# Attention with sums over four key tiles: GpSimd adds pairs of pair sums before TensorE sums them

## The chip, the cores and the metric

The kernel runs on one core of a Trainium2 chip. Its time is the device time of one execution in microseconds (us). A core has five engines with instruction streams of their own, which meet through semaphores: TensorE (PE, matrix products; PEld is its loading of weights), VectorE (DVE), ScalarE (ACT), GpSimd (POOL) and SyncE (SP, which issues DMAs).

## What is computed

Two layers work on x of shape (2, 256, 64, 64), that is 2 batches of 4096 tokens with 256 channels. The first is a state-space layer with a convolution, the second attention and a mixture of 8 experts. The change is in the attention alone:

```
qkv = (x @ w_qkv.T) -> q, k, v of (B=2, H=8, N=4096, d=32)
attn = q @ k.T * C ** -0.5 - eye(N) * 1e9
attn = softmax(attn / temperature)
out  = (attn @ v) @ w_proj.T + b_proj
```

The softmax is built from three pieces: the maximum of each query's scores, the exponentials of the shifted scores, and their sum over all 4096 keys. The change is in how that sum is formed.

## The kernel before

`attention_layer` starts at line 1015 and has one block in which each engine has its stream. Heads are worked in pairs, 8 pairs of heads in all (`G`), and for each pair the queries in 8 chunks of 512 (`KC`). One chunk of one pair of heads is a **turn**: 64 turns, and the 8 turns of a pair of heads are written out in the loop body, so the loop runs 8 times. In the listing c is the chunk in the pass.

A turn goes over 32 key tiles of 128 keys (`NKT`), one per **step** k. In a step PE runs, in this order: the scores of key tile k+1 for both heads (line 1361) into one of two PSUM tiles `ps_s`; a unit of the running maxima (line 1335, tile `ps_m` with three banks), which belongs to a later turn; the values (line 1377), exponentials of tile k times v, added up in `ps_o`; a second unit of maxima; and in every odd step from 3 on one group of **sums** (line 1387). In steps 30 and 31 it also sums the last two key tiles alone (line 1393). At the start of a turn the values of tiles 0 and 1 both stand in step 1, since DVE first has to copy `ps_o` out (line 1261). Some steps hold extra small products that take a query's own key out (lines 1339 and 1365).

The other engines: ACT forms the exponentials of a key tile for both heads, 128 x 1024 (line 1234), into one of 8 slots of the tile `ex`. DVE takes the maxima of each unit out of PSUM (line 1244, 64 a turn) and copies the output tile (line 1261). POOL adds the exponentials of key tiles 2i and 2i+1 into slot i % 5 of the tile `es` (`add_pair`, line 1207), for the 15 **pairs** i = 0 to 14 of a turn (`PAIRS`); PE then multiplies this pair sum by a column of ones (`sums`), so that one group of products covers two key tiles. Between pair 9 and pair 10 POOL also runs `split_shift` (lines 1193 to 1199), seven small dependent steps of 128 x 8 that prepare the shift of the next turn; PE turns its result in step 25.

What orders the work: each engine works strictly in the order of its stream. `add_pair` waits for the two exponentials (`ex_ready`) and for the slot of `es` to be read by PE (`es_used`). ACT waits, before it refills a slot pair of `ex`, for the pair add that read it 8 key tiles earlier (`es_ready`) and for the values (`v_used`). `sums(turn, i)` waits for `es_ready`; pair i is summed in step 2i + 3. PE may put scores of tile k+1 out only when the exponential of tile k-1 is done.

Of the kernel before, what the change touches and what calls it, by code (L numbers as in the profile page):

```python
# [7 lines left out]
ALU = mybir.AluOpType  # L8
# [1006 lines left out]
def attention_layer(nc, sems, ctx, w, q_parts, k_parts, v_rows, scale_col, o_rows, sum_rows, shift_parts):  # L1015

    def sb(name, shape, dt=F32):
        return ctx.enter_context(nc.sbuf_tensor("at_" + name, shape, dt))

    def sem(name):  # L1020
        return sems.enter_context(nc.semaphore("at_" + name))
# [5 lines left out]
    KC = L // T  # L1027
    PAIRS = NKT // 2 - 1
    EX = 8
    ES = 5  # L1030
# [5 lines left out]
    BANKS = 3  # L1036
    SPLIT = 7
    EARLY = ES
    QH = T // 2
    QUARTERS = [slice(HD * n, HD * (n + 1)) for n in range(P // HD)]  # L1040
    GROUPS = [(qh, s, slice(HD * (2 * qh + s), HD * (2 * qh + s + 1))) for qh in range(2) for s in range(2)]
# [10 lines left out]
    mrow = sb("mrow", [P, 3, 2 * QT])  # L1052
# [6 lines left out]
    es = sb("es", [P, ES, 2, T])  # L1059
# [20 lines left out]
    ex_ready = sem("ex_ready")  # L1080
    v_used = sem("v_used")
    es_ready = sem("es_ready")
    es_used = sem("es_used")
    o_copied = sem("o_copied")
    o_stored = sem("o_stored")

    def slot_of(u):
        return u + (1 if u >= TURN_AT else 0)
# [7 lines left out]
    with nc.Block() as block:  # L1096
# [80 lines left out]
        @block.gpsimd  # L1177
        def _(pool):
            g = nc.gpsimd

            def split_shift(tau):

                count = [0]

                def step(ins):
                    count[0] += 1
                    ins.then_inc(split_steps, 1)
                    if count[0] < SPLIT:
                        pool.wait_ge(split_steps, SPLIT * (tau + 1) + count[0])

                pool.wait_ge(max_final, tau + 1)
                pool.wait_ge(parts_turned, tau + 1)
                step(g.tensor_tensor(mrow[:, 1], mrow[:, 0], unit[:], ALU.mult))
                step(g.tensor_tensor(mp16[:, 0], mrow[:, 1], none[:], ALU.add))
                step(g.tensor_tensor(mp[:, 0], mp16[:, 0], none[:], ALU.add))
                step(g.tensor_tensor(mrow[:, 2], mrow[:, 1], mp[:, 0], ALU.subtract))
                step(g.tensor_tensor(mp16[:, 1], mrow[:, 2], none[:], ALU.add))
                step(g.tensor_tensor(mp[:, 1], mp16[:, 1], none[:], ALU.add))
                step(g.tensor_tensor(mp[:, 2], mrow[:, 2], mp[:, 1], ALU.subtract))
                assert count[0] == SPLIT  # L1200

            def add_pair(turn, i):
                pair = turn * PAIRS + i
                pool.wait_ge(ex_ready, turn * NKT + (2 * i + 2))
                pool.wait_ge(es_used, pair + 1)
                e = 2 * i % EX
                g.tensor_tensor(es[:, i % ES], ex[:, e], ex[:, e + 1], ALU.add).then_inc(es_ready, 1)  # L1207

            g.memset(unit[:], -1.0 / SHIFT_UNIT)
            g.memset(none[:], 0.0)  # L1210
            g.memset(mp[:], 0.0).then_inc(split_steps, SPLIT)
            g.memset(es[:], 0.0).then_inc(es_ready, EARLY)
            pool.wait_ge(split_steps, SPLIT)
            pool.wait_ge(es_ready, EARLY)
            split_shift(0)
            with pool.Fori(0, G) as gi:
                for c in range(KC):
                    for i in range(PAIRS):
                        if i == (NKT - LEAD) // 2:
                            split_shift(gi * KC + c + 1)  # L1220
                        add_pair(gi * KC + c, i)

        @block.scalar
        def _(act):
# [11 lines left out]
        @block.vector  # L1236
        def _(dve):
            v = nc.vector

            def take_max(tau, par, u):  # L1240

                slot = slot_of(u)
                dve.wait_ge(max_scores, UNITS * tau + u + 1)
                v.tensor_reduce(mx[:, par, u // (2 * QT), u % (2 * QT):u % (2 * QT) + 1], ps_m[:, slot % BANKS], AX.X, ALU.max)\  # L1244
                    .then_inc(max_taken, 1)

            def copy_parts(tau):

                dve.wait_ge(parts_turned, tau + 1)
                if not isinstance(tau, int):  # L1250
                    dve.wait_ge(shift_stored, 48 * (tau - 1))
                v.tensor_copy(mpt[:], ps_m[0:3 * 2 * QT, TURN_AT % BANKS, 0:P]).then_inc(parts_copied, 1)

            def last_max(tau, par):
                dve.wait_ge(max_taken, UNITS * (tau + 1))
                v.tensor_reduce(mrow[:, 0], mx[:, par].rearrange("p k u -> p u k"), AX.X, ALU.max).then_inc(max_final, 1)

            def copy_out(turn):
                dve.wait_ge(v_used, EX + NKT * turn)
                dve.wait_ge(o_stored, 128 * turn)  # L1260
                v.tensor_copy(o_sb[:], ps_o[:]).then_inc(o_copied, 1)

            for j in range(QB):
                v.memset(q_st[j][3 * HD:QR], 0.0)
            v.memset(k_main[3 * HD:QR], SHIFT_UNIT).then_inc(set_up, 1)
            v.memset(ones[:], 1.0)
            v.memset(ps_o[:], 0.0)
            v.memset(mx[:], 0.0).then_inc(set_up, 1)
            dve.wait_ge(w_loaded, 16)
            v.tensor_copy(identb[:], ident[:]).then_inc(set_up, 1)  # L1270
            v.tensor_scalar(identm[:], ident[:], OWN_OUT, None, ALU.mult).then_inc(set_up, 1)  # L1271
            v.memset(ex[:], 0.0).then_inc(v_used, EX)
            v.memset(mrow[:], 0.0).then_inc(es_used, EARLY)
            dve.wait_ge(set_up, 4)
            dve.wait_ge(v_used, EX)
            dve.wait_ge(es_used, EARLY)
            for u in range(UNITS):
                if u == TURN_AT:
                    copy_parts(0)
                take_max(0, 0, u)  # L1280
            last_max(0, 0)
            for u in range(2 * LEAD):
                if u == TURN_AT:
                    copy_parts(1)
                take_max(1, 1, u)
            with dve.Fori(0, G) as g:
                for c in range(KC):
                    turn = g * KC + c
                    for k in range(NKT):
                        for m in range(2):  # L1290
                            u = 2 * (k + LEAD) + m
                            if u < UNITS:
                                take_max(turn + 1, (c + 1) % 2, u)
                            else:
                                if u - UNITS == TURN_AT:
                                    copy_parts(turn + 2)
                                if u == UNITS:
                                    dve.wait_ge(max_final, turn + 1)
                                take_max(turn + 2, c % 2, u - UNITS)
                            if u == UNITS - 1:  # L1300
                                last_max(turn + 1, (c + 1) % 2)
                            if k == 0 and m == 0:
                                copy_out(turn)
            copy_out(G * KC)

        @block.tensor
        def _(pe):
# [74 lines left out]

            def sums(turn, i):

                pe.wait_ge(es_ready, turn * PAIRS + (i + 1 + EARLY))
                for qh, s, rows in GROUPS:
                    ins = t.matmul(ps_o[rows, QH:T], ones[:], es[:, i % ES, s, qh * QH:(qh + 1) * QH],  # L1387
                                   start=False, stop=False, skip_group_check=True)
                ins.then_inc(es_used, 1)
# [19 lines left out]
            with pe.Fori(0, G) as g:  # L1409
                for c in range(KC):  # L1410
                    turn = g * KC + c
# [17 lines left out]
                    for k in range(NKT):  # L1429
                        for s in range(2):  # L1430
                            if k + 1 < NKT:
                                gen, uses, cd = ahead(0)
                                scores(turn * NKT + k + 1, gen, uses, cd, k + 1, s)
                            else:
                                gen, uses, cd = ahead(1)
                                scores(turn * NKT + NKT, gen, uses, cd, 0, s)
                        unit(k, 0)
                        if k > 1:
                            values(turn, g + 1, k)
                        unit(k, 1)  # L1440
                        if k == 1:
                            values(turn, g + 1, 0)
                            values(turn, g + 1, 1)
                        if k % 2 and k > 1:
                            sums(turn, (k - 3) // 2)
                        if k >= NKT - 2:
                            last_sums(k)

# [570 lines left out]
```

## Time and profile before

| | |
|---|---|
| median of 3 runs | 7310.07 us (7303.1 to 7311.94) |
| profiled execution | 7309.93 us |
| its span | 7307.7 us |
| PE busy | 6696.4 us, 92% |
| DVE busy | 5750.8 us, 79% |
| ACT busy | 4048.8 us, 55% |
| POOL busy | 3633.9 us, 50% |
| mean granted clock of PE | 0.955 |

The span is the time from the first to the last instruction. Busy is the time in which at least one instruction of an engine runs. The products of four quadrants run side by side, so the duration of one record (about 380 ns) is not what it costs; the distance from one group's start to the next one's is. The attention is the stretch from about 2600 to 5980 us.

### The profile page before, as it was taken

How to read it: one execution, taken by the hardware profiler on the slowest of the kernel's cores; microseconds unless marked ns; L12 is line 12 of the kernel's file. 1: busy time of each engine (PE TensorE's matmuls, PEld its weight loads, DVE VectorE, ACT ScalarE, POOL GpSimd, SP SyncE). 2: the span in 40 equal slices, each digit the busy share in tenths (PEclk: the TensorE clock that was granted, in tenths of full speed). 3: DMA queues.
4: the chain of work that ended last, by engine and by line, in shares of the span. 5: the costliest groups of instructions: out<-in, count | busy, mean ns of one | idle time of the engine just before them, and what ended most of it. 6: DMA issues, size and time to landing. Idle time of an engine off the chain costs nothing. (4 is left out here: it accounts for less than half of the span.)

```text
span 7307.7 us, 187918 instructions
## 1 busy us (share of the span) xinstructions
PE 6696.4 (92%) x70098; PEld 3621.6 (50%) x70098; DVE 5750.8 (79%) x8087; ACT 4048.8 (55%) x4504; POOL 3633.9 (50%) x1970
## 2 busy tenths in 40 slices
PE   5889888888888989999999999999999978999999
PEld 2333333333333446666665666666666653434443
DVE  5999999999994488888888888888888874444444
ACT  3555555555553436666666667676666653333333
POOL 1656566565660037677676767677776750000000
PEclk9989999899998979999999999999999988999999
DMA  2222222222224620101001010100001021211111
GB/s 89 82 75 78 76 77 82 75 77 76 78 81 134 189 63 11 38 11 32 17 17 31 9 40 9 40 9 24 24 16 33 11 73 59 78 52 58 73 52 67
DMA packets 186936, 403.95 MB, mean 55 GB/s; under 512 B 29827, under 2 KB 101855, under 8 KB 183530
## 3 DMA queue, kind: packets, MB, share of 16 engines
q1 hardware_dynamic: 186090, 392.56, 16.8%
q8 instruction: 545, 8.93, 0.5%
q14 instruction: 301, 2.47, 0.1%
HBM read 314.24 MB, written 78.21 MB: 54 GB/s over the span
## 5 line engine op out<-in xcount | busy, mean ns | idle before, releaser
L1244 DVE TENSOR_REDUCE at_mx<-at_ps_m 128x1 f32<-128x512 f32 x4184 | 2783.4, 690 | 520.3 <-PE at_ps_m L1335 436.8
L1234 ACT ACTIVATE at_ex<-at_ps_s,score_scale 128x1024 f32<-128x1024 f32 x2048 | 2276.2, 1114 | 1123.5 <-PE at_ps_s L1361 839.6
L1207 POOL TENSOR_TENSOR at_es<-at_ex 128x1024 f32<-128x1024 f32 x960 | 2280.7, 2378 | 935.8 <-ACT at_ex L1234 934.6
L1335 PE MATMUL at_ps_m<-at_k_max,at_q 96*32 96x512 f16 x16736 | 1803.8, 387 | 27.3 <-DVE at_identm L1271 17.3
L579 POOL TENSOR_TENSOR l_st<-l_st,l_bcb 128x1024 f32<-128x1024 f32 x512 | 1203.8, 2351 | 882.3 <-DVE l_last L480 565.5
L1361 PE MATMUL at_ps_s<-at_q,at_k_main 99*32 99x512 f16 x16392 | 1355.3, 382 | 23.7 <-issue 23.7
L1377 PE MATMUL at_ps_o<-at_ex,at_v 128*32 128x256 f32 x16384 | 1321.1, 381 | 13.5 <-issue 13.1
L502 DVE TENSOR_TENSOR_SCAN l_st<-l_dec,l_last,l_psd 128x512 f32<-128x512 f32 x1024 | 1248.7, 1258 | 1.9 <-ACT l_dec L387 1.7
L669 PE MATMUL l_psy<-l_st,l_ident 128*128 128x512 f32 x2064 | 1007.8, 637 | 227.5 <-POOL l_st L579 226.2
L669 PEld LDWEIGHTS l_psy<-l_st,l_ident 128*128 128x128 f32 x2064 | 409.7, 203 | 806.3 <-issue 490.1
L1335 PEld LDWEIGHTS at_ps_m<-at_k_max,at_q 96*32 96x32 f16 x16736 | 592.9, 96 | 372.2 <-DVE at_mx L1244 65.1
L387 ACT ACTIVATE l_dec<-l_dt,l_neg_a 128x512 f32<-128x512 f32 x1024 | 651.9, 713 | 195.1 <-DVE l_st L502 195.1
L1361 PEld LDWEIGHTS at_ps_s<-at_q,at_k_main 99*32 99x32 f16 x16392 | 586.4, 97 | 327.9 <-issue 50.9
L1377 PEld LDWEIGHTS at_ps_o<-at_ex,at_v 128*32 128x32 f32 x16384 | 587.1, 110 | 298.3 <-ACT at_ex L1234 144.9
L491 DVE TENSOR_TENSOR l_psd<-l_dtx,l_bcb 128x512 f32<-128x512 f32 x1024 | 710.8, 737 | 6.9 <-DVE l_st L502 4.7
L1387 PE MATMUL at_ps_o<-at_es,at_ones 128*32 128x256 f32 x7680 | 619.5, 379 | 0.0
L1801 PE MATMUL ex_psh<-ex_xn,ex_w 128*128 128x512 f32 x1032 | 510.2, 641 | 0.0
L1814 PE MATMUL ex_psy<-ex_hg,ex_w 128*128 128x512 f32 x1024 | 466.3, 598 | 36.4 <-DVE ex_hg L1672 36.4
L1387 PEld LDWEIGHTS at_ps_o<-at_es,at_ones 128*32 128x32 f32 x7680 | 288.8, 111 | 124.8 <-POOL at_es L1207 5.1
L1814 PEld LDWEIGHTS ex_psy<-ex_hg,ex_w 128*128 128x128 f32 x1024 | 191.8, 190 | 296.4 <-issue 234.8
L1801 PEld LDWEIGHTS ex_psh<-ex_xn,ex_w 128*128 128x128 f32 x1032 | 206.1, 205 | 259.0 <-issue 258.6
L1620 ACT ACTIVATE ex_hg<-ex_psh,ex_b 128x512 f32<-128x512 f32 x256 | 166.0, 683 | 248.7 <-PE ex_psh L1801 247.8
(222 smaller groups left out, 5021.9 us busy)
## 6 DMA issues: line engine op xcount, KB each, us to landing
l_bcb<-bc_rows SPq DMA_DIRECT2D x259, 512.0 KB, 3.7
ex_gb<-gates SPq DMA_DIRECT2D x17, 2048.0 KB, 7.0
at_v<-v_rows SPq DMA_DIRECT2D x36, 512.0 KB, 4.4
v_rows<-qkv_vt SPq DMA_DIRECT2D x64, 256.0 KB, 2.9
at_k_max<-k_parts SPq DMA_DIRECT2D x108, 128.0 KB, 2.7
at_k_main<-k_parts SPq DMA_DIRECT2D x108, 128.0 KB, 2.7
at_q<-q_parts SPq DMA_DIRECT2D x198, 64.0 KB, 2.0
l_xb<-in_x SPq DMA_DIRECT2D x18, 512.0 KB, 4.8
```

The lines of the kernel that those rows point to most:

```text
L491: v.tensor_tensor(psd[:, m % 2], dtx[j][:, m], bcb[:, n % BC_SLOTS, 0], ALU.mult).then_inc(drive_ready, 1)
L502: v.tensor_tensor_scan(st[:, n % SLOTS, m], dec[:, n % 2, m], psd[:, m % 2], last[:, n, m:m + 1], ALU.mult, ALU.add).then_inc(states_ready, 1)
L579: g.tensor_tensor(part, part, bcb[:, n % BC_SLOTS, 1].unsqueeze(1).to_broadcast([P, MT // 2, T]), ALU.mult).then_inc(hc_ready, 1)
L669: ins = t.matmul(psy[:, m], ident[:], st[:, n % SLOTS, m], start=False, stop=(n == NS - 1), skip_group_check=True)
L1207: g.tensor_tensor(es[:, i % ES], ex[:, e], ex[:, e + 1], ALU.add).then_inc(es_ready, 1)
L1234: nc.scalar.activation(ex[:, k % EX], ps_s[:, k % 2], ACT.Exp, scale=scale_col).then_inc(ex_ready, 1)
L1244: v.tensor_reduce(mx[:, par, u // (2 * QT), u % (2 * QT):u % (2 * QT) + 1], ps_m[:, slot % BANKS], AX.X, ALU.max)\
L1335: ins = t.matmul(ps_m[rows, slot % BANKS], q_st[c % QB][0:3 * HD, s, q * P + rows.start:q * P + rows.stop], k_max[:, s, kc * T:(kc + 1) * ...
L1361: ins = t.matmul(ps_s[rows, k % 2, s], k_main[:, s, k * P + rows.start:k * P + rows.stop], q_st[c % QB][:, s], start=True, stop=True)
L1377: ins = t.matmul(ps_o[rows, 0:QH], v_sb[:, k, s * 2 * HD:s * 2 * HD + HD], ex[:, k % EX, s, qh * QH:(qh + 1) * QH], start=(k == 0), stop=( ...
L1387: ins = t.matmul(ps_o[rows, QH:T], ones[:], es[:, i % ES, s, qh * QH:(qh + 1) * QH], start=False, stop=False, skip_group_check=True)
L1801: ins = t.matmul(psh[:, e % 2, m], w1[:, e, k, m * P:(m + 1) * P], xn[j][:, k], start=(k == 0), stop=(k == KT - 1))
```

## The change

POOL forms four further sums in each turn. After pair i+1, for i in `FOURS` = 0, 3, 6 and 9, it adds `es` slot i+1 onto slot i (`add_four`), so that slot i holds the sum over four key tiles. It waits on `es_ready` for its own pair i+1 first. PE then sums slot i once for pairs i and i+1. Pairs 2, 5, 8, 11, 12, 13 and 14 stay as they were. A turn has 11 groups of sums in place of 15, in the steps that `SUM_AT` names (pair: step), and 19 adds on POOL in place of 15. A slot of `es` that PE no longer reads (the second of a four) is free again when `four_ready` says that it was added. The table also moves the sums: the groups now stand in steps 9, 10, 15, 17, 21, 23 and 27 to 31. In the prologue the clear of `mrow` is split between DVE and POOL.

```diff
+    FOURS = (0, 3, 6, 9)
+    SUM_AT = {0: 9, 2: 10, 3: 15, 5: 17, 6: 21, 8: 23, 9: 27, 11: 28, 12: 29, 13: 30, 14: 31}
+    USES = len(SUM_AT)
+    def uses_before(i):
+        return sum(h < i for h in SUM_AT)
...
             def add_pair(turn, i):
-                pair = turn * PAIRS + i
+                last = i - ES if i >= ES else i - ES + PAIRS
+                base = turn if i >= ES else turn - 1
                 pool.wait_ge(ex_ready, turn * NKT + (2 * i + 2))
-                pool.wait_ge(es_used, pair + 1)
+                if last in SUM_AT:
+                    pool.wait_ge(es_used, base * USES + (uses_before(last + 1) + USES))
+                else:
+                    pool.wait_ge(four_ready, base * len(FOURS) + (FOURS.index(last - 1) + 1 + len(FOURS)))
                 e = 2 * i % EX
                 g.tensor_tensor(es[:, i % ES], ex[:, e], ex[:, e + 1], ALU.add).then_inc(es_ready, 1)
+
+            def add_four(turn, i):
+                pool.wait_ge(es_ready, turn * PAIRS + (i + 2 + EARLY))
+                g.tensor_tensor(es[:, i % ES], es[:, i % ES], es[:, (i + 1) % ES], ALU.add).then_inc(four_ready, 1)
...
                         add_pair(gi * KC + c, i)
+                        if i - 1 in FOURS:
+                            add_four(gi * KC + c, i - 1)
...
             def sums(turn, i):
-                pe.wait_ge(es_ready, turn * PAIRS + (i + 1 + EARLY))
+                if i in FOURS:
+                    pe.wait_ge(four_ready, turn * len(FOURS) + (FOURS.index(i) + 1 + len(FOURS)))
+                else:
+                    pe.wait_ge(es_ready, turn * PAIRS + (i + 1 + EARLY))
...
-                        if k % 2 and k > 1:
-                            sums(turn, (k - 3) // 2)
+                        for i in SUM_AT:
+                            if SUM_AT[i] == k:
+                                sums(turn, i)
```

In what follows p0 to p14 are the pair adds on POOL and F0, F3, F6 and F9 the added sums.

## Rows read from the trace of the kernel before

**Rows 1.** The page: busy times, and the busy tenths of 40 slices.

```profile
PE 6696.4 (92%) x70098; PEld 3621.6 (50%) x70098; DVE 5750.8 (79%) x8087; ACT 4048.8 (55%) x4504; POOL 3633.9 (50%) x1970
...
PE   5889888888888989999999999999999978999999
```

**Rows 2.** The view of one line: DVE's copies of the output tile.

```profile
L1261 DVE COPY at_o_sb<-at_ps_o x65: 678/680/690, 2659.0 to 5980.3; 128x512 f32<-128x512 f32 x65
```

**Rows 3.** Windows from copy to copy: length, busy (instructions) of PE, PEld, DVE, ACT, POOL; clock; DMA.

```profile
3958.63:4009.25 50.62, 50.37 (x949) 32.15 (x949) 43.52 (x69) 35.61 (x33) 37.03 (x22) 1.00 0.04 10
4009.25:4059.99 50.74, 50.57 (x969) 32.99 (x957) 43.61 (x68) 35.54 (x33) 36.92 (x22) 1.00 0.04 10
4059.99:4110.93 50.94, 50.70 (x973) 31.99 (x969) 43.72 (x68) 35.55 (x33) 36.93 (x22) 1.00 0.04 10
4110.93:4161.90 50.97, 50.72 (x973) 32.88 (x969) 43.74 (x69) 35.55 (x33) 36.95 (x22) 1.00 0.04 10
4161.90:4212.97 51.07, 50.83 (x973) 39.90 (x969) 43.70 (x68) 35.55 (x33) 36.89 (x22) 1.00 0.04 10
4212.97:4264.40 51.43, 51.19 (x1005) 33.94 (x1001) 43.88 (x68) 35.57 (x33) 37.02 (x22) 1.00 0.15 40
4264.40:4320.21 55.81, 51.88 (x984) 33.55 (x981) 43.67 (x68) 35.75 (x33) 37.00 (x22) 0.97 0.24 71
4320.21:4375.65 55.44, 52.84 (x965) 32.30 (x957) 43.70 (x68) 35.44 (x33) 36.93 (x22) 0.94 0.05 14
```

**Rows 4.** Timeline at a loop's end, PE: start, us, instruction, idle before.

```profile
4313.13 0.62 PE L1387 MATMUL at_ps_o<-at_es,at_ones 128*32 128x256 f32 x8
...
4317.88 0.62 PE L1361 MATMUL at_ps_s<-at_q,at_k_main 99*32 99x512 f16 x4 [3.69 <-issue]
```

**Rows 5.** Timeline at an ordinary turn's end, all engines.

```profile
4057.64 0.62 PE L1387 MATMUL at_ps_o<-at_es,at_ones 128*32 128x256 f32 x8
...
4058.07 0.61 PE L1393 MATMUL at_ps_o<-at_ex,at_ones 128*32 128x256 f32 x8
...
4059.17 2.12 ACT L1234 ACTIVATE at_ex<-at_ps_s,score_scale 128x1024 f32<-128x1024 f32 x2 [0.97 <-PE at_ps_s L1361]
...
4059.99 0.68 DVE L1261 COPY at_o_sb<-at_ps_o 128x512 f32<-128x512 f32 x1
...
4060.45 2.37 POOL L1207 TENSOR_TENSOR at_es<-at_ex 128x1024 f32<-128x1024 f32 x1 [4.59 <-ACT at_ex L1234]
```

**Rows 6.** Timeline around the small steps and pair 10, all engines.

```profile
4296.11 0.20 POOL L1198 TENSOR_TENSOR at_mp<-at_mp,at_none 128x8 f32<-128x8 f16 x1
...
4296.38 0.20 POOL L1199 TENSOR_TENSOR at_mp<-at_mrow,at_mp 128x8 f32<-128x8 f32 x1
...
4296.55 4.73 POOL L1207 TENSOR_TENSOR at_es<-at_ex 128x1024 f32<-128x1024 f32 x2
...
4299.11 0.65 PE L1387 MATMUL at_ps_o<-at_es,at_ones 128*32 128x256 f32 x8
```

**Rows 7.** The view of one line: POOL's pair adds, ns min/median/max.

```profile
L1207 POOL TENSOR_TENSOR at_es<-at_ex x960: 2338/2377/2413, 2659.3 to 5974.6; 128x1024 f32<-128x1024 f32 x192
```

**Rows 8.** Timeline of POOL: pairs 1, 8 and 9, pairs 10 and 11.

```profile
4063.59 2.38 POOL L1207 TENSOR_TENSOR at_es<-at_ex 128x1024 f32<-128x1024 f32 x1 [0.77 <-ACT at_ex L1234]
...
4085.82 2.38 POOL L1207 TENSOR_TENSOR at_es<-at_ex 128x1024 f32<-128x1024 f32 x1 [0.67 <-ACT at_ex L1234]
4088.86 2.38 POOL L1207 TENSOR_TENSOR at_es<-at_ex 128x1024 f32<-128x1024 f32 x1 [0.66 <-ACT at_ex L1234]
...
4093.03 4.71 POOL L1207 TENSOR_TENSOR at_es<-at_ex 128x1024 f32<-128x1024 f32 x2
```

**Rows 9.** Timeline of POOL: pair 1 after the loop's jump.

```profile
4328.81 2.38 POOL L1207 TENSOR_TENSOR at_es<-at_ex 128x1024 f32<-128x1024 f32 x1 [6.01 <-ACT at_ex L1234]
```

**Rows 10.** Windows around the loop's jump (columns as in rows 3).

```profile
4318.00:4322.00 4.00, 2.52 (x31) 0.88 (x27) 1.89 (x3) 1.11 (x1) 1.54 (x1) 0.50 0.42 140
...
4326.00:4330.00 4.00, 4.00 (x73) 2.53 (x68) 2.25 (x4) 2.20 (x2) 1.19 (x1) 0.83 0.10 26
```

More of the change, by code:

```diff
@@ L1082, in attention_layer @@
     es_ready = sem("es_ready")
+    four_ready = sem("four_ready")
     es_used = sem("es_used")
@@ L1212, in _ @@
             g.memset(es[:], 0.0).then_inc(es_ready, EARLY)
+            g.memset(mrow[:, 1], 0.0).then_inc(four_ready, len(FOURS))
             pool.wait_ge(split_steps, SPLIT)
             pool.wait_ge(es_ready, EARLY)
+            pool.wait_ge(four_ready, len(FOURS))
             split_shift(0)
@@ L1272, in _ @@
             v.memset(ex[:], 0.0).then_inc(v_used, EX)
-            v.memset(mrow[:], 0.0).then_inc(es_used, EARLY)
+            v.memset(mrow[:, 0], 0.0).then_inc(es_used, USES)
             dve.wait_ge(set_up, 4)
             dve.wait_ge(v_used, EX)
-            dve.wait_ge(es_used, EARLY)
+            dve.wait_ge(es_used, USES)
             for u in range(UNITS):
```

## The prediction

> **What bounds the kernel now.** I read the engines' shares and the slices first [rows 1]: in the attention part, about slices 15 to 33 of 40, TensorE (PE) shows 9 almost throughout. The 65 copies of the output tile, one at each turn's start, run from 2659.0 to 5980.3 us [rows 2]: 64 turns in 3321 us, 45% of the span, 51.9 us a turn. The eight turns of one pass of the loop, cut from copy to copy, last 50.62, 50.74, 50.94, 50.97, 51.07, 51.43, 55.81 and 55.44 us [rows 3]. In the six ordinary ones PE is busy for all but 0.17 to 0.25 us, at clock 1.00; VectorE (DVE) works 43.7 us, ScalarE (ACT) 35.6 and GpSimd (POOL) 36.9. So an ordinary turn is PE's own work. The last two are longer because PE stands still where its loop jumps back (3.69 us in one gap, released by nothing the profile shows [rows 4]) and then runs at half clock; the change touches neither.
>
> **What is removed on PE.** One group of sums (four quadrants, two passes each) holds PE for 0.43 us: it starts at 4057.64, the next at 4058.07 [rows 5]. Scores and values take as long and a unit of maxima half of it, so the 3.04 us between pairs 8 and 9 (4085.82 and 4088.86 [rows 8]), two steps with one group of sums, are seven such lengths: 0.435. Four fewer a turn are 4 x 0.435 = 1.74 us, and 64 x 1.74 = 111 us. Were PE the bound afterwards too, the time would be 7310 - 111 = 7199 us.
>
> **What is added on POOL.** Four adds a turn of the same 128x1024 form. Two in a row take 4.73 us against 2.37 for one, so they start 2.36 us apart [rows 6]. The added sum has both operands in the sum tiles; no row shows that, the nearest is the pair add itself. Bounds: 2338 and 2413 ns, the shortest and longest of the 960 [rows 7]. I take 2.36, the spacing measured in the place concerned. POOL's work a turn goes from 36.9 to 36.9 + 4 x 2.36 = 46.4 us; PE alone would need 50.9 - 1.74 = 49.1. That average leaves 2.7 us, but the work isn't free to lie anywhere, since the last pairs of a turn arrive late and PE needs them in the same turn.
>
> **The new wait on POOL.** Each added sum waits for POOL's own previous add. The small steps of the shift show such a wait: 0.20 us long, started every 0.28 us, so 0.08 after the recorded end [rows 6], where adds that wait for nothing start 0.02 before it. I take 0.10 us for each, 0.40 a turn. Bounds: nothing, and the 0.17 us that POOL needs after ACT's end (of ACT's two from 4059.17, 2.12 long together, the first is over at about 4060.28, and POOL starts at 4060.45 [rows 5]), 0.19 with the overlap lost. Behind the waiting sum stand the later pair adds, and behind those ACT, which may refill a score tile only when its pair is added.
>
> The Trainium skill, GPSIMD Engine Reference, "2.1 Instruction dispatch", says that completion holds back only what waits on the semaphore, while the next Pool instruction starts core by core before the last has finished. The overlap of 0.02 us agrees, and by that rule the four waits lose at least this overlap, which speaks against rival A; the page gives no figure for the rest, so the sum keeps the row's 0.10.
>
> **The chain on POOL, in one turn.** Time zero is the copy of the output tile. Pair 1 is added from 3.60 on (4063.59 - 4059.99 [rows 5, 8]): it waits for the exponentials of keys 2 and 3, which come through PE and DVE's copy at the turn's start, and none of that changes. From there POOL no longer finds a pause. Without the four sums it waits about 0.7 us before each pair (0.77 and 0.66 in the two rows [rows 8]); a sum of 2.46 every three pairs takes more than three of these pauses, and PE's steps without a sum bring the pairs still sooner. The order is p1 F0 p2 p3 p4 F3 p5 p6 p7 F6 p8 p9, the shift's seven small steps, p10 F9 p11 p12 p13 p14. From p9 to p10 with the small steps between are 4.17 us (4088.86 to 4093.03) [rows 8]. The other 16 distances are 16 x 2.36 = 37.76; with 4.17 and 0.40, p14 starts 42.33 after p1 and ends at 42.33 + 2.38 = 44.71. From POOL's end to PE's first product on its result are 0.20 us (two adds from 4296.55, the first over at 4298.91, products at 4299.11 [rows 6]). Delivery: 3.60 + 44.71 + 0.20 = 48.51.
>
> **When PE wants it.** In the turn from 4009.25 the last pair sum starts at 4057.64, 48.39 after the copy [rows 3, 5]; with 1.74 us less before it, 46.65. So PE waits 1.86 us in all. It doesn't wait at once. A step is one key tile: scores 0.435, two maxima of 0.217, values 0.435, together 1.305 us. The sums of p11 to p14 stand in steps 28 to 31, so from the first to the last PE needs three steps and four groups (p11, p12, p13 and the first of the last two keys), 3.915 + 1.74 = 5.65 us, and POOL 3 x 2.36 = 7.08. p11 is wanted at 46.65 - 5.65 = 41.0 and delivered at 48.51 - 7.08 = 41.4; there the waiting begins, and it goes on at p12, p13 and p14. F9 comes at 39.1 for a want of 39.3. Everything behind the waiting product (scores, maxima, values) waits with it; ACT and DVE have 15 and 7 us a turn to spare, so they follow.
>
> **The sum.** From the last pair sum to the next copy are 2.35 us [rows 5], so an ordinary turn lasts 48.51 + 2.35 = 50.86 us, whatever PE's extra work with the diagonal is. Against the six lengths [rows 3]: +0.24, +0.12, -0.08, -0.11, -0.21, -0.57. In the turn of 4264.40 the last pair sum starts at 4313.13 [rows 4], 48.73 after the copy, now 48.51: -0.22, then the same standstill. In the turn of 4320.21 pair 1 starts at 4328.81, 8.60 after the copy [rows 9]: 8.60 + 44.71 + 0.20 + 2.35 = 55.86 against 55.44, +0.42. Eight turns: -0.41 us; eight passes: -3.3, say -4 with the first turn, which has no standstill before it. The prologue's changes (one clear is split, POOL waits once more) are under 1 us. From the profiled execution's 7309.93 us that gives 7306; it lies 0.1 us from the median of 7310.07, so nothing is corrected. The 111 us taken from PE come back as PE's wait for POOL.
>
> **Rivals.**
> - A, POOL's chain is shorter: the own waits cost nothing. -0.40 x 64 = -26 us: 7280. For it: the records' ends on POOL are rough. Against it: seven small steps with the same wait show 0.08 each.
> - B, PE stays the bound: 7199. It needs a chain 1.86 us shorter, 2.25 us per add instead of 2.36; the shortest of 960 is 2338 ns [rows 7].
> - C, slower: POOL's adds, now without pauses, run longer, and the wait takes what ACT's handover takes. The single adds with pauses are recorded at 2.38 [rows 8], the longest at 2.41 [rows 7]. At 2.39 apart 16 distances give +0.48, four waits of 0.19 instead of 0.10 +0.36: 0.84 x 64 = 54 us: 7360. It decides from 0.29 us a turn on, where the 0.2% are passed. Against it: 2.36 was measured with PE, ACT and DVE all at work.
> - D, slower by the clock: PE's new waits let its clock fall. After the 3.69 us gap the windows show 0.50 for 8 us and 0.83 for four more [rows 10], and the turn with that gap has 0.97 [rows 3], a loss of 0.03 x 55.81 = 1.7 us. Once in every turn, ahead of pair 1: 64 x 1.7 = 107 us: 7413. Against it: my waits are 0.2 to 0.6 us each, with PE at work between them, and the start of an ordinary turn has a gap of that kind and keeps 1.00.
>
> The Trainium skill, TensorE: Matmul & The Clock Gate, "HAM oscillation — how this bites in real kernels", describes a kernel whose repeated waits take the clock to half each time. The rows agree for the long gap; whether several short ones do it no row here shows. By that rule it would be D.
>
> **How the numbers follow.** Forecast 0.62, A 0.13, B 0.06, C 0.13, D 0.06. About 0.2%, 15 us, is what a measurement of this kernel can tell from no change: 7295 to 7325. The forecast's own range is 7285 to 7335 (0.01 us per add over 16 distances is 10 us); of its 0.62 some 0.10 falls below the band, 0.10 above, 0.42 inside. Faster 0.10 + 0.13 + 0.06 = 0.29, the same 0.42, slower 0.10 + 0.13 + 0.06 = 0.29. The range 7272 to 7355 holds the forecast, A and most of C, and leaves out B, D and C's end.
>
> **What would show it.** Right: adds on POOL 19 a turn and nearly 46 to 47 us busy, 2.36 apart with 2.46 ahead of each sum; POOL's only long pauses around pair 0; PE's waits for POOL at the groups 11 to 14, together about 1.9 us a turn, some 110 us; ordinary turns alike at 50.9. Wrong: turns of 49.1 to 49.5 with little wait for POOL (B); waits of ACT for POOL; distances above 2.38 (C); clock under 0.99 in ordinary turns (D); or a first wait at F3 or F6, which would put the chain's start elsewhere.

## The result, and the profile after

The changed kernel takes 7271.89 us (median of 5, 7267.29 to 7279.18) against 7310.07 us (7303.1 to 7311.94): a ratio of 0.995, 95% interval 0.9936 to 0.9965. It is 0.5% faster, 38 us, where 111 us of work were taken from TensorE. The forecast was 7306; the measured time lies on the lower edge of the range 7272 to 7355, to within 0.1 us. All but 2 us of the gain are in the attention, whose 65 copies of the output tile run over 3284.9 us now and 3321.3 before [rows 2]:

```profile
L1282 DVE COPY at_o_sb<-at_ps_o x65: 680/681/692, 2660.5 to 5945.4; 128x512 f32<-128x512 f32 x65
```

The page of the changed kernel (busy times, slices, groups; it answers to [rows 1, 7]):

```profile
PE 6617.9 (91%) x68050; PEld 3385.2 (47%) x68050; DVE 5729.4 (79%) x8087; ACT 4050.4 (56%) x4504; POOL 4213.3 (58%) x2227
...
PE   5889888888898989999999999999999978999999
...
POOL 1656566566661039899898989899898960000000
...
L1219 POOL TENSOR_TENSOR at_es<-at_ex 128x1024 f32<-128x1024 f32 x960 | 2260.4, 2377 | 303.9 <-ACT at_ex L1255 303.9
...
L1224 POOL TENSOR_TENSOR at_es<-at_es 128x1024 f32<-128x1024 f32 x256 | 608.6, 2377 | 20.1
...
L1411 PE MATMUL at_ps_o<-at_es,at_ones 128*32 128x256 f32 x5632 | 448.2, 383 | 41.7 <-POOL at_es L1219 41.2
```

POOL went from 6 or 7 tenths to 8 or 9 in the attention. Its 256 added sums take 2377 ns like the pair adds, and the records of PE's group of sums fell from 7680 to 5632.

The windows from copy to copy (columns as in [rows 3], to which they answer): an ordinary turn and the two around the loop's jump.

```profile
4049.26:4099.74 50.48, 49.53 (x941) 31.02 (x937) 43.45 (x68) 35.57 (x33) 46.04 (x26) 1.00 0.04 10
...
4251.05:4304.88 53.83, 49.93 (x952) 31.22 (x949) 43.30 (x69) 35.57 (x33) 46.02 (x26) 1.00 0.24 69
4304.88:4360.15 55.27, 51.25 (x926) 30.25 (x925) 43.27 (x68) 35.67 (x33) 46.03 (x26) 0.94 0.07 21
```

The six ordinary turns of this pass last 50.40 to 50.50 us, all alike, where they went from 50.62 to 51.43 before; POOL works 46.0 of them, and the clock is 1.00. Of PE's 50.5 us only 49.5 are busy.

The timeline of POOL in the turn from 4049.26 (pair 1, F0, pairs 2 to 4; pairs 8 and 9; pair 10, F9, pairs 11 to 14; answers to [rows 8]):

```profile
4052.86 2.37 POOL L1219 TENSOR_TENSOR at_es<-at_ex 128x1024 f32<-128x1024 f32 x1 [0.79 <-ACT at_ex L1255]
4055.30 2.36 POOL L1224 TENSOR_TENSOR at_es<-at_es 128x1024 f32<-128x1024 f32 x1
4057.62 7.06 POOL L1219 TENSOR_TENSOR at_es<-at_ex 128x1024 f32<-128x1024 f32 x3
...
4076.61 4.74 POOL L1219 TENSOR_TENSOR at_es<-at_ex 128x1024 f32<-128x1024 f32 x2
...
4083.15 2.37 POOL L1219 TENSOR_TENSOR at_es<-at_ex 128x1024 f32<-128x1024 f32 x1
4085.60 2.38 POOL L1224 TENSOR_TENSOR at_es<-at_es 128x1024 f32<-128x1024 f32 x1
4087.93 9.39 POOL L1219 TENSOR_TENSOR at_es<-at_ex 128x1024 f32<-128x1024 f32 x4
```

From pair 1 on there is no pause. The timeline's end of the same turn (PE's groups for F9 and pairs 11 to 14, and DVE's copy; answers to [rows 5]):

```profile
4088.74 0.61 PE L1411 MATMUL at_ps_o<-at_es,at_ones 128*32 128x256 f32 x8
...
4090.49 0.60 PE L1411 MATMUL at_ps_o<-at_es,at_ones 128*32 128x256 f32 x8
...
4092.70 0.64 PE L1411 MATMUL at_ps_o<-at_es,at_ones 128*32 128x256 f32 x8 [0.31 <-POOL at_es L1219]
...
4095.04 0.64 PE L1411 MATMUL at_ps_o<-at_es,at_ones 128*32 128x256 f32 x8 [0.40 <-POOL at_es L1219]
...
4097.37 0.64 PE L1411 MATMUL at_ps_o<-at_es,at_ones 128*32 128x256 f32 x8
...
4099.74 0.68 DVE L1282 COPY at_o_sb<-at_ps_o 128x512 f32<-128x512 f32 x1
```

Pair 11's group starts 1.75 us after F9's, no later than PE's own 1.74 us of work allows; the next three come 2.21, 2.34 and 2.33 us apart. PE's work between those is one step and its groups, 1.74, 1.74 and 2.17 us, so it waits for POOL at pairs 12, 13 and 14, about 0.5, 0.6 and 0.2 us, some 1.2 us in this turn. Pair 14's product starts at 4097.37, 0.05 us after POOL's end at 4087.93 + 9.39 = 4097.32.

### The profile page after: what moved, and what is told of

Its sections match the earlier page's. It is cut to its first block and busy times, and to the rows that moved or that the text cites. A ratio compares the mean times of both kernels' runs of the same rounds, so it can differ in the third digit from the quotient of the medians.

```text
span 7270.1 us, 184079 instructions
## 1 busy us (share of the span) xinstructions
PE 6617.9 (91%) x68050; PEld 3385.2 (47%) x68050; DVE 5729.4 (79%) x8087; ACT 4050.4 (56%) x4504; POOL 4213.3 (58%) x2227
## 5 line engine op out<-in xcount | busy, mean ns | idle before, releaser
L1219 POOL TENSOR_TENSOR at_es<-at_ex 128x1024 f32<-128x1024 f32 x960 | 2260.4, 2377 | 303.9 <-ACT at_ex L1255 303.9
L1356 PE MATMUL at_ps_m<-at_k_max,at_q 96*32 96x512 f16 x16736 | 1754.8, 387 | 26.2 <-DVE at_identm L1292 17.3
L1382 PE MATMUL at_ps_s<-at_q,at_k_main 99*32 99x512 f16 x16392 | 1327.4, 381 | 20.9 <-issue 20.9
L1398 PE MATMUL at_ps_o<-at_ex,at_v 128*32 128x256 f32 x16384 | 1295.9, 381 | 13.5 <-issue 13.1
L1356 PEld LDWEIGHTS at_ps_m<-at_k_max,at_q 96*32 96x32 f16 x16736 | 549.5, 95 | 413.2 <-DVE at_mx L1265 82.8
L1382 PEld LDWEIGHTS at_ps_s<-at_q,at_k_main 99*32 99x32 f16 x16392 | 547.9, 98 | 356.0 <-issue 49.3
L1398 PEld LDWEIGHTS at_ps_o<-at_ex,at_v 128*32 128x32 f32 x16384 | 534.0, 110 | 341.1 <-ACT at_ex L1255 191.4
L1224 POOL TENSOR_TENSOR at_es<-at_es 128x1024 f32<-128x1024 f32 x256 | 608.6, 2377 | 20.1
L1411 PE MATMUL at_ps_o<-at_es,at_ones 128*32 128x256 f32 x5632 | 448.2, 383 | 41.7 <-POOL at_es L1219 41.2
```

Source lines behind the costliest of these rows:

```text
L1356: ins = t.matmul(ps_m[rows, slot % BANKS], q_st[c % QB][0:3 * HD, s, q * P + rows.start:q * P + rows.stop], k_max[:, s, kc * T:(kc + 1) * ...
L1382: ins = t.matmul(ps_s[rows, k % 2, s], k_main[:, s, k * P + rows.start:k * P + rows.stop], q_st[c % QB][:, s], start=True, stop=True)
L1398: ins = t.matmul(ps_o[rows, 0:QH], v_sb[:, k, s * 2 * HD:s * 2 * HD + HD], ex[:, k % EX, s, qh * QH:(qh + 1) * QH], start=(k == 0), stop=( ...
```

## The experiments

Ratios are to the kernel before, on the same chip. Turns are ordinary ones, from copy to copy.

**Added sums of 8 columns.**

```diff
-                g.tensor_tensor(es[:, i % ES], es[:, i % ES], es[:, (i + 1) % ES], ALU.add).then_inc(four_ready, 1)
+                g.tensor_tensor(es[:, i % ES, 0, 0:8], es[:, i % ES, 0, 0:8], es[:, (i + 1) % ES, 0, 0:8], ALU.add).then_inc(four_ready, 1)
```

> The changed kernel with its four added sums cut to 8 columns instead of 1024, so that all waits, the 11 groups on TensorE and their steps stay, and only GpSimd's work goes (the sums of pairs 1, 4, 7 and 10 are left out of the result). Theory (GpSimd's unbroken chain from pair 1 to pair 14 sets the turn, 44.5 us of 50.5): the chain falls by about 4 x 2.1 = 8.5 us, TensorE is the bound again, ordinary turns 50.95 - 1.74 = 49.2 us, time about 7190 to 7205. Rival (the new places of the sums, or VectorE's pace in the steps without one, hold the turn at 50.5): 7265 to 7275, turns of 50.4.

7189.79 us, ratio 0.9846 (0.9831 to 0.9861). The kernel leaves nearly all of pairs 1, 4, 7 and 10 out of the sum. The window of one turn:

```profile
4061.90:4111.10 49.20, 48.95 (x941) 30.48 (x937) 43.31 (x69) 35.54 (x33) 37.63 (x26) 1.00 0.03 8
```

With the same steps for the sums and the same waits, but 37.6 us of POOL instead of 46.0, the turn falls to 49.2. The new places of the sums cost nothing; POOL's work held the changed kernel at 50.5.

**Three added sums.**

```diff
-    FOURS = (0, 3, 6, 9)
-    SUM_AT = {0: 9, 2: 10, 3: 15, 5: 17, 6: 21, 8: 23, 9: 27, 11: 28, 12: 29, 13: 30, 14: 31}
+    FOURS = (0, 3, 6)
+    SUM_AT = {0: 9, 2: 10, 3: 15, 5: 17, 6: 21, 8: 23, 9: 25, 10: 27, 11: 28, 12: 29, 13: 30, 14: 31}
```

> Three added sums in a turn (0, 3, 6); pairs 9 and 10 are summed by TensorE one by one, 12 groups. Theory: GpSimd's chain is 2.43 us shorter and would allow 48.05 us, so TensorE decides: 50.95 - 3 x 0.435 = 49.65 us a turn, time 7272 - 0.8 x 64 = about 7220 (7210 to 7235), faster than the changed kernel though TensorE works more. Rival (TensorE's work decides in the changed kernel too): one group more, 0.435 x 64 = 28 us slower than the changed kernel, 7300.

7219.65 us, ratio 0.9885 (0.987 to 0.99): one group more on PE, and 52 us faster than the change (47 by the two ratios). The window of one turn, then POOL's last five pairs and the next turn's first:

```profile
4069.34:4118.95 49.61, 49.37 (x949) 30.53 (x945) 43.36 (x68) 35.58 (x33) 43.65 (x25) 1.00 0.03 10
```

```profile
4053.62 11.70 POOL L1219 TENSOR_TENSOR at_es<-at_ex 128x1024 f32<-128x1024 f32 x5
4069.79 2.37 POOL L1219 TENSOR_TENSOR at_es<-at_ex 128x1024 f32<-128x1024 f32 x1 [4.47 <-ACT at_ex L1255]
```

PE is busy for 49.37 of 49.61 us, POOL is done at 4065.32, 4.0 us ahead of the next copy at 4069.34 (2.42 in the changed kernel): POOL has slack again and PE is the bound. This is the fastest kernel measured here that computes everything.

**Five added sums, the last in step 30, and in step 31.**

```diff
-    FOURS = (0, 3, 6, 9)
+    FOURS = (0, 3, 6, 9, 12)
-    SUM_AT = {..., 9: 27, 11: 28, 12: 29, 13: 30, 14: 31}
+    SUM_AT = {..., 9: 27, 11: 28, 12: 30, 14: 31}    # second kernel: 12: 31
```

> Five added sums in a turn (0, 3, 6, 9, 12), 10 groups on TensorE. Theory: the chain grows by one add with its own wait, 2.34 + 0.09 = 2.43 us, and nothing on TensorE pays it back; where pair 14 stays last, the turn grows to 52.9 us, time 7272 + 64 x 2.43 = about 7427 (7405 to 7435). Rival (TensorE's work decides): 28 us faster than the changed kernel, 7244.

> The kernel with five added sums, and the last of them summed in step 31 ahead of pair 14 instead of step 30, nothing else. With step 30 the ordinary turn was 54.33 us where the chain alone allows 50.47 + 2.43 = 52.9, TensorE stood 3.59 us in one wait and ran at a granted clock of 0.57 behind it. Theory (the chain gives 52.9, the rest is the clock after that one wait): the wait is cut in two by a step of work, the clock stays at 1.00, turns of 52.9 us and about 7427 (7415 to 7440). Rival (the rest is the order of TensorE's work behind the late sum, whatever the clock): 7500 to 7520.

7518.31 us, ratio 1.0294 (1.0278 to 1.031), and 7498.64 us, ratio 1.0266 (1.0249 to 1.0283). The direction was right, the size 91 and 72 us short. PE in the first kernel, and its window (columns as in [rows 3]):

```profile
4030.48 1.08 PE L1411 MATMUL at_ps_o<-at_es,at_ones 128*32 128x256 f32 x8 [3.59 <-POOL at_es L1224]
...
4034.26 0.60 PE L1411 MATMUL at_ps_o<-at_es,at_ones 128*32 128x256 f32 x8
```

```profile
4030.00:4034.00 4.00, 3.52 (x44) 1.61 (x48) 0.23 (x1) 0.61 (x1) 2.73 (x2) 0.57 0.02 4
```

PE waits 3.59 us in one piece for F12 and comes back at a granted clock of 0.57: from this group to the next are 3.78 us, for which it needs 2.17 at full clock. So the turn is 54.3, not 52.9. The same trace holds the counterpart: the seventh turn of a pass, in two passes of the loop (columns as in [rows 3]).

```profile
4308.17:4360.96 52.79, 49.32 (x965) 30.54 (x961) 43.47 (x69) 35.54 (x33) 48.27 (x27) 1.00 0.15 39
4748.55:4802.99 54.44, 50.91 (x966) 31.45 (x961) 43.55 (x69) 35.56 (x33) 48.39 (x27) 0.97 0.13 38
```

The order of work is the same and the wait for F12 nearly so (3.22 and 3.29 us), but in the first the clock stays at 1.00 and the turn lasts the 52.8 us that the chain allows; of the eight such turns two kept the clock (52.8 and 52.9 us) and six lost it (54.3 to 54.4). So what comes on top of the chain is the clock, and not the order of PE's work behind the late sum. In the second kernel the wait is cut in two, with one group between:

```profile
4081.13 0.64 PE L1411 MATMUL at_ps_o<-at_es,at_ones 128*32 128x256 f32 x8 [2.09 <-POOL at_es L1224]
4083.44 1.08 PE L1411 MATMUL at_ps_o<-at_es,at_ones 128*32 128x256 f32 x8 [1.66 <-POOL at_es L1219]
```

```profile
4082.00:4086.00 4.00, 2.56 (x25) 1.10 (x29) 0.00 (x0) 0.00 (x0) 1.38 (x1) 0.61 0.00 0
4086.00:4090.00 4.00, 4.00 (x59) 1.97 (x55) 3.17 (x5) 2.23 (x2) 2.35 (x1) 0.54 0.05 13
```

The group after the first wait still runs at full pace (0.64 us), the one after the second takes 1.08, and the windows show 0.61 and 0.54: that didn't keep the clock. Up to the waits the sum comes out here too: in the turn from 4032.98 pair 1 starts at 4036.57 and pair 14 ends at 4083.38, so 3.59 + 46.81 and the 2.4 us to the copy give 52.8, my 52.9; the rest up to the 54.43 measured comes behind the wait. My expectation that two shorter waits would keep the clock fell; the chain and the clock as its two causes stand.

**The added sums issued later.** Three of them one pair later, and then only F3 and F6:

```diff
-                        if i - 1 in FOURS:
-                            add_four(gi * KC + c, i - 1)
+                        if i - 2 in FOURS[:3]:           # second kernel: FOURS[1:3]
+                            add_four(gi * KC + c, i - 2)
+                        if i - 1 == FOURS[3]:            # second kernel: in (FOURS[0], FOURS[3])
+                            add_four(gi * KC + c, i - 1)
```

> The changed kernel with the first three added sums issued one pair later (F0 after pair 2, F3 after pair 5, F6 after pair 8), so that the add that they wait for is over when they come up; F9 as it was. Same adds, same groups and steps on TensorE. Theory: each of the three own waits costs 0.08 to 0.10 us in the chain, -0.27 us a turn, -17 us: about 7255 (7248 to 7265), and GpSimd starts these adds 2.34 us after the one before instead of 2.43. Rival (the own wait costs nothing, or the time goes elsewhere): 7272, no difference.

> As the kernel with three late added sums, but F0 stays behind pair 1, so that only F3 and F6 come up after their input is done. There three own waits went and the turn stayed at 50.4, since GpSimd then stood 0.24 us ahead of pair 2, where F0 had been. Theory (that pause ate the gain): with F0 in its place no pause comes, two own waits of 0.09 go, turns of 50.3 us, -0.17 x 64 = -11 us, about 7261. Rival (an own wait costs the chain nothing): turns of 50.47, 7272.

The first: 7276.84 us (7268.53 to 7278.9), ratio 0.9962 (0.9949 to 0.9976), no gain over the change. POOL there (pairs 1 and 2, F0):

```profile
4050.41 2.37 POOL L1219 TENSOR_TENSOR at_es<-at_ex 128x1024 f32<-128x1024 f32 x1 [0.78 <-ACT at_ex L1257]
4053.02 2.37 POOL L1219 TENSOR_TENSOR at_es<-at_ex 128x1024 f32<-128x1024 f32 x1 [0.24 <-ACT at_ex L1257]
4055.35 2.37 POOL L1224 TENSOR_TENSOR at_es<-at_es 128x1024 f32<-128x1024 f32 x1
```

F0 now starts without a wait, but pair 2 has not arrived when its place comes: 0.24 us of pause took most of what three own waits gave. With F0 back in its place: 7256.39 us (7250.46 to 7259.92), ratio 0.9932 (0.9918 to 0.9945), turns of 50.2. POOL there (pairs 2 to 5, F3):

```profile
4095.74 9.37 POOL L1219 TENSOR_TENSOR at_es<-at_ex 128x1024 f32<-128x1024 f32 x4
4105.08 2.37 POOL L1224 TENSOR_TENSOR at_es<-at_es 128x1024 f32<-128x1024 f32 x1
```

F3 starts 0.03 us before the recorded end of pair 5 (4105.11), where behind its own wait F0 started 0.07 after pair 1's (4055.23): 0.10 us for each own wait, as the forecast had it.

**Two waits fewer in the small steps.** Steps 1 and 2 both from the maxima, steps 4 and 5 both from step 3's result:

```diff
-                step(g.tensor_tensor(mrow[:, 1], mrow[:, 0], unit[:], ALU.mult))
-                step(g.tensor_tensor(mp16[:, 0], mrow[:, 1], none[:], ALU.add))
+                step(g.tensor_tensor(mrow[:, 1], mrow[:, 0], unit[:], ALU.mult), False)    # no wait behind it
+                step(g.tensor_tensor(mp16[:, 0], mrow[:, 0], unit[:], ALU.mult))
...
-                step(g.tensor_tensor(mrow[:, 2], mrow[:, 1], mp[:, 0], ALU.subtract))
-                step(g.tensor_tensor(mp16[:, 1], mrow[:, 2], none[:], ALU.add))
+                step(g.tensor_tensor(mrow[:, 2], mrow[:, 1], mp[:, 0], ALU.subtract), False)
+                step(g.tensor_tensor(mp16[:, 1], mrow[:, 1], mp[:, 0], ALU.subtract))
```

> The changed kernel with the same seven small steps, two pairs of them made independent of each other, so that two of six own waits go. Theory (every tenth of a microsecond on GpSimd's chain is one of the turn): the small step goes from 0.28 to about 0.20 us apart in two places, -0.15 us a turn, -10 us: 7262 (7255 to 7270), turns of 50.3. Rival (the chain has slack somewhere): 7272, turns of 50.47.

7253.91 us, ratio 0.9931 (0.9918 to 0.9945), turns of 50.2: two tenths of a microsecond less on POOL's chain are two tenths less of the turn.

**One small step of seven.**

```diff
-                step(...)   # seven steps
+                g.tensor_tensor(mp[:, 0], mrow[:, 0], unit[:], ALU.mult).then_inc(split_steps, SPLIT)
```

> The changed kernel with one of the shift's seven small steps left on GpSimd and the other six left out (the shift that is subtracted from the scores is then not the right one; all waits and transfers stay). What the move to VectorE was to show, without VectorE. Theory (GpSimd's chain sets the turn): the chain is 1.7 us shorter, below TensorE's own 49.2; turns of 49.2 to 49.3 us and 7190 to 7205. Rival (the wait for the shift's input, not the steps, stands in the chain): about 50.4 us a turn and 7265.

7194.9 us, ratio 0.9848 (0.9833 to 0.9863), turns of 49.2. The kernel leaves the other six steps out, so its shift is not the right one, but without 1.7 us of small steps the chain lies below PE's own work, and all of the expected gain is there.

**Four idle adds in the kernel before.**

```diff
                         add_pair(gi * KC + c, i)
+                        if i - 1 in FOURS:
+                            add_spare(gi * KC + c, i - 1)    # waits as add_four does, 128x1024, a tile of its own
```

> The kernel before (15 groups of sums in their old steps) with four further adds of the same size on GpSimd into a tile that nobody reads, in the places of the added sums and with their waits. Nothing is taken from TensorE. Theory (the order on GpSimd and the step in which TensorE wants each sum decide, not the average load): pair 11 ends 41.0 us after the copy, its old step 25 wants it at 38.8, so TensorE waits 2.2 us there and the later ones follow at its pace: turns of about 53.1 us, 7304 + 64 x 2.2 = about 7445 (7420 to 7460). Rival (only the load counts: 46.0 us of GpSimd's time in 50.9): no change, 7300 to 7310.

7489.56 us, ratio 1.0252 (1.0235 to 1.027), turns of 53.66 (53.1 expected), 45 us beyond the expected time. PE's waits for POOL in one turn (the groups of pairs 8, 10 and 11):

```profile
4061.03 0.64 PE L1398 MATMUL at_ps_o<-at_es,at_ones 128*32 128x256 f32 x8 [0.36 <-POOL at_es L1210]
...
4067.54 0.64 PE L1398 MATMUL at_ps_o<-at_es,at_ones 128*32 128x256 f32 x8 [0.23 <-POOL at_es L1210]
...
4072.40 0.64 PE L1398 MATMUL at_ps_o<-at_es,at_ones 128*32 128x256 f32 x8 [1.29 <-POOL at_es L1210]
```

POOL there, in the turn whose copy is at 4030.76 (F0; pairs 11 to 13):

```profile
4036.89 2.37 POOL L1215 TENSOR_TENSOR at_spare<-at_spare 128x1024 f32<-128x1024 f32 x1 [0.17 <-POOL at_es L1210]
...
4069.98 7.18 POOL L1210 TENSOR_TENSOR at_es<-at_ex 128x1024 f32<-128x1024 f32 x3
```

Pair 11 ends 41.6 us after the copy and not 41.0: each idle add, which waits for two semaphores, starts 0.16 us after the pair's end, and three pairs take 7.18 to 7.20 us and not 7.06. That is the 0.6 us a turn that the expectation lacked, most of the 45 us; why the pairs are that much further apart here, no run shows. POOL works 46.1 us of 53.7 and still holds PE up, most at pair 11 in its old step 25. So the adds in the old steps cost 2.5%, although POOL has 7 us to spare. What the later steps of `SUM_AT` and the four groups less each give was not taken apart: the adds with the later steps and all 15 groups weren't run.

**The shift on VectorE.** Three ways: the seven steps as they are, one behind each of seven maxima; nine steps with one operand from SBUF each; POOL keeps the scaling and DVE does eight steps, all written as reductions.

```diff
-                        if i == (NKT - LEAD) // 2:
-                            split_shift(gi * KC + c + 1)        # third kernel: only the scaling stays here
...
                                 take_max(turn + 2, c % 2, u - UNITS)
+                                if u - UNITS < SPLIT:            # third kernel: steps behind maxima 4 to 9
+                                    shift_step(turn + 1, u - UNITS)
```

> The changed kernel with the seven small steps of the shift moved from GpSimd to VectorE, one behind each of the seven maxima that follow the last one of a turn, so that none waits. The four added sums stay. Theory (GpSimd's chain sets the turn): the chain loses the steps' 1.8 us, the last pair sum comes at 46.3 us after the copy, earlier than the 46.65 at which TensorE wants it; TensorE decides at 49.2 to 49.3 us a turn, about 7190 to 7205, as fast as with added sums of 8 columns. VectorE goes from 43.4 to about 44.5 us of 49. Rival (the four waits of TensorE come from the added sums themselves, which come before or after the shift): no gain, 7272.

> The changed kernel with the shift on VectorE again, now in nine steps that each read one operand from SBUF (products with a constant, copies, and a subtraction written as the reduction of a pair of neighbours), one behind each of nine maxima. Where VectorE did it with two operands a step (7646 us), a step took 1.8 us while GpSimd was adding and 0.15 while it was idle. Theory A (the delay belongs to steps with two operands from SBUF; with one they take 0.1 to 0.3 us): GpSimd's chain is 1.8 us shorter, VectorE 45 us busy, turns 49.2 to 49.4, about 7190 to 7210, the full gain of the four groups taken from TensorE. Theory B (any step of VectorE on SBUF waits for GpSimd's add): nine delays of up to 1.8 us, 7650 or more. Between the two: the forms that wait are seen one by one in the trace.

> The changed kernel (four added sums) with the shift cut in two: GpSimd keeps one small step, the scaling, and VectorE does the other eight, each written as a reduction (over one element, with its sign turned, or over a pair of neighbours), the only form that took 0.15 us beside GpSimd's adds where copies and products with a constant took 1.0 to 1.9 us. Theory (the delay belongs to the form, and GpSimd's chain sets the turn): all eight steps take 0.15 to 0.17 us, GpSimd's chain is 1.6 us shorter, TensorE decides: turns of 49.2 to 49.3 us, 7190 to 7205, with nothing left out, faster than three added sums (7220). Rival (a step behind another of VectorE's own waits for GpSimd whatever its form, and the two reductions seen were lucky): delays of 1 to 2 us again and 7300 to 7600.

The first: 7646.49 us, ratio 1.0465 (1.0447 to 1.0482). The timeline of POOL and DVE there:

```profile
4068.28 7.02 POOL L1199 TENSOR_TENSOR at_es<-at_ex 128x1024 f32<-128x1024 f32 x3
...
4068.76 0.27 DVE L1250 TENSOR_REDUCE at_mrow<-at_mx 128x8 f32<-128x64 f32 x1
...
4071.21 1.80 DVE L1253 TENSOR_TENSOR at_mp<-at_mrow,at_none 128x8 f16<-128x8 f32 x1
...
4077.68 2.35 POOL L1199 TENSOR_TENSOR at_es<-at_ex 128x1024 f32<-128x1024 f32 x1
...
4080.58 0.15 DVE L1257 TENSOR_TENSOR at_mp<-at_mp,at_none 128x8 f32<-128x8 f16 x1
```

A step of 128x8 takes 1.80 us: from 4071.21 to 4073.01, when the second of POOL's three adds is over (4068.28 + 2 x 2.34 + the overlap). At 4080.58 POOL has just stopped (4080.03), and the same kind of step takes 0.15. The reduction at 4068.76 isn't held up though POOL is adding (0.27 us, as in the kernel before). The Trainium skill, GPSIMD Engine Reference, "1. Specifications", says that GpSimd's SBUF interfaces are shared with VectorE and contended by VectorE's instructions with two SBUF inputs or in a 2-port mode; the trace agrees on the two inputs (1.80 against 0.15 us), and I had overlooked it when I wrote the expectation. The price shows in a turn:

```profile
4097.56:4152.85 55.29, 50.98 (x917) 27.45 (x917) 50.17 (x76) 35.54 (x33) 44.62 (x19) 0.97 0.03 9
```

VectorE is busy for 50.2 us, up from 43.3, so it takes the maxima out of PSUM late and TensorE waits for them, twice for about 1.5 us in this turn.

The second: 7626.12 us, ratio 1.0433 (1.0416 to 1.045). There:

```profile
4070.48 2.35 POOL L1205 TENSOR_TENSOR at_es<-at_es 128x1024 f32<-128x1024 f32 x1
4070.95 1.91 DVE L1256 TENSOR_SCALAR at_pr<-at_mp 128x8 f32<-128x8 f16 x1
...
4072.79 2.34 POOL L1200 TENSOR_TENSOR at_es<-at_ex 128x1024 f32<-128x1024 f32 x1
4073.37 0.15 DVE L1257 TENSOR_REDUCE at_pr<-at_pr 128x8 f32<-128x16 f32 x1
```

A product with a constant (1.91 us, to 4072.86, where POOL's F9 is over) and a copy (1.8) wait too, with one operand; the reduction at 4073.37 takes 0.15 in the midst of POOL's add. So it goes by the form of the instruction, and neither theory holds as I put it. Whether copies and products ran in the 2-port mode that the Trainium skill names in the section cited above, no trace here shows.

The third: 7233.69 us, ratio 0.99 (0.9884 to 0.9917). All eight steps take 0.15 to 0.16 us. The turn is 49.81 and not 49.2 for another reason, in DVE's last step and PE's turning of its result:

```profile
4065.64 0.16 DVE L1269 TENSOR_REDUCE at_mp<-at_pr 128x8 f32<-128x16 f32 x1
...
4065.86 0.28 PE L1383 MATMUL at_ps_m<-at_ident,at_mp 128*24 128x128 f32 x1 [0.51 <-DVE at_mp L1269]
```

```profile
4079.31:4129.12 49.81, 49.06 (x941) 30.74 (x937) 43.67 (x77) 35.58 (x33) 44.76 (x20) 1.00 0.03 9
```

PE stands 0.51 us for the last of the eight steps, which I had put one maximum ahead of the point where PE wants it. Steps placed earlier weren't tried; 7190 to 7200, the value of the kernels that leave work out, would be the aim.

## Why the prediction was right

- **PE's part held.** Four groups less are 1.74 us: with POOL out of the way the turn is 49.2, from 50.9. PE's waits for POOL take back 1.2 to 1.3 us of it where 1.86 were forecast.
- **The chain decides, held.** Unbroken from pair 1 to pair 14, pair 1 at 3.60 after the copy (4052.86 - 4049.26), TensorE waiting at pairs 12 to 14 (forecast from 11 on, where the sum now comes just in time) and no longer seeing its extra work with the diagonal: all in the trace. Three, four, five added sums, shorter small steps and late sums move the turn as a chain would.
- **Its length was off by 0.38 us a turn,** which is the size of the error: 50.86 forecast, 50.48 measured. The chain took 44.46 instead of 44.71: adds start 2.34 to 2.345 us apart (7.06 for three, 9.39 for four) and not 2.36, which I took from one pair of adds of 4.73 us [rows 6]; the pair of 4.71 us in [rows 8] would have given 2.34. And from POOL's end to PE's product there are 0.05 us and not 0.20: I read the handover in a turn where PE still had work in front of it [rows 6]. 0.25 + 0.15 - 0.02 (2.37 to the copy) = 0.38, times 64 is 24 us of the 34.
- **The other 10 us** lie mostly in the turns around the loop's jump, forecast +0.2 a pass. In the pass shown they last 53.83 + 55.27 = 109.1 us, against 55.81 + 55.44 = 111.25 before [rows 3] and 111.45 forecast; on the mean of all eight passes 107.9, against 109.3 before and 109.5 forecast. Of this 1.6 a pass the shorter chain explains 0.8. The standstill at the jump is shorter too, 3.0 us on the mean of its seven against 3.4 before; why, wasn't tested.
- **What came out otherwise is the size.** It forecast 4 us, too little to be told from no change, and put a gain of more than 15 us at 0.29; the gain is 38 us and clear of the noise. The mechanism is the one described, in a chain that is 0.4 us shorter than its sum.
- **Rival A** (the own waits cost nothing) gives 7280 and came nearer to the time by chance: the trace shows F0 0.07 us after pair 1's end, and taking two of these waits away is worth 0.2 us a turn. **B** would need the chain to be shorter by another 1.2 us. **C** didn't come: adds without pauses aren't longer (2377 ns each, as before). **D** didn't come here, with clock 1.00 in ordinary turns, but its mechanism did with five added sums, where PE waited 3.2 to 3.6 us at once, or 2.1 and 1.7. With waits of 0.2 to 0.6 us it cost nothing. The kernel that the Trainium skill describes (TensorE: Matmul & The Clock Gate, "HAM oscillation — how this bites in real kernels"), which I had weighed for D, waits about 3 to 5 us each time; the trace with one wait of 3.59 us agrees (0.57), and the one with 2.09 and 1.66 us shows the same loss from shorter waits (0.61 and 0.54).

## What to carry to other kernels

When work is moved from the bound engine to one with room, don't compare loads (46.0 us in 50.9 looked free): follow the receiving engine's order from its last pause to the last result that is wanted in the same round, and stop adding where that chain meets the bound engine's own time. Here that was at three added sums, not four. And look first at the steps in which the results are wanted, then at the amount of work.

## What was unexpected of the hardware

- VectorE's small copies, casts, products with a constant and two-operand steps on SBUF waited for the end of GpSimd's add in flight (0.6 to 1.9 us each on the mean, 0.15 where GpSimd was idle); reductions on SBUF did not (0.15 us), nor did the maxima from PSUM (0.69 us before and after). So small steps beside GpSimd's adds can be written as reductions.
- The clock fell behind two waits of 2.09 and 1.66 us with one group of products between them (0.54 to 0.61), but not behind three of 0.2 to 0.6 us with 1.7 to 2.2 us of work between them. Behind one wait of 3.2 to 3.3 us it fell in six of eight like turns and stayed at 1.00 in two.
- A wait of POOL for its own last add costs 0.10 us (2.44 us from start to start, 2.34 without it).
